# Root order in the closing of the scans, similarity kept in PSUM, gate exponential placed earlier with idle products, in a two-layer decoder kernel on one Trainium2 core

## The chip, the core and the metric

The kernel runs on one core of one Trainium2 chip. The metric is device time in microseconds (us) of one execution. The program is one launch with hand-written queues: every engine (TensorE or PE, VectorE or DVE, ScalarE or ACT, GpSimd or POOL, SyncE or SP) has its instructions in a fixed order, and semaphores tie them together.

## The reference, cut to what matters

`x` is 4 batches of 256 tokens of width 256. Six blocks follow each other, each added to its input and normalised over the width:

```
x = layernorm(x + mamba2(x))                       # layer 0, state-space mixer
x = layernorm(x + xattn(x, ctx))                   # layer 0
x = layernorm(x + mix(x) / sqrt(8) + bias)         # layer 0, feed-forward
x = layernorm(x + bi_mamba(x))                     # layer 1, scans in both directions
x = layernorm(x + rope_attention(x, ctx))          # layer 1, 16 heads
x = layernorm(x + experts(x))                      # layer 1, one of 8 experts per token

xattn:    kv  = ctx @ W_k.T + b_k;  out = x @ kv;  sim = out @ kv.T * 256**-0.5
          sim = (sim - mean(sim)) * rsqrt(var(sim) + 1e-6) * gamma + beta
          return softmax(sim)
bi_mamba: r = forward + backward + h;  r = layernorm(r) * g + b;  return r @ w_out + b_out
experts:  gate = sigmoid(slope * (score - center)), from projections of x
          the expert with the largest gate is picked; its low-rank product of x is
          weighted with the gate and added to (1 - gate) * x
```

`mean` and `var` of the similarity go over the 256 context positions of a token.

## The kernel before, in words

A batch is two tiles of 128 tokens; `x_tok` holds x by tokens, `x_feat` by features. Three places are touched.

**`middle`** (556 to 612 us) does both remaining blocks of layer 0 and the input projection of layer 1, batch by batch, with an order of steps written out by hand for each engine. For the similarity of batch b, TensorE (`similarity`, L170) fills one of two PSUM banks `ps_sim[:, b % 2]`, VectorE takes the statistics from there (`sim_stats`), GpSimd turns the variance into 1/sqrt (`root`, L297 and L300), and VectorE normalises (`sim_norm`) in two passes of two instructions: L359 subtracts the mean, multiplies by gamma and goes from PSUM to the SBUF tensor `sim`; L364 multiplies by the root and adds beta, from `sim` to `sim`. L367 takes the maximum, for ScalarE's exponentials. TensorE may refill the bank once the first pass has counted `sim_read`. GpSimd also adds the feed-forward bias to x (`add_bias`, L307), between the roots, and VectorE adds the feed-forward product (`add_ffn`, L384), on which TensorE's next product waits. Idle products (`keep_busy`, L200) stand between TensorE's steps.

**`bi_end`** (1112 to 1172 us) closes the two scans. TensorE multiplies by the output weights (`way_out(0)` to `way_out(3)`, L2016), VectorE sums and takes statistics (`sum_way`, L2182, L2170, L2171), GpSimd makes the root (L2003, L2006), VectorE scales (L2176), TensorE transposes (`turn_total`, L2033), ScalarE evacuates with gain and shift, and TensorE multiplies by the last weights (`last_out`, L2046). TensorE's order is way_out(0), (1), (2), turn_total(0), way_out(3), turn_kv, turn_total(1), fold(0), last_out(0), turn_total(2), last_out(1), fold(1), turn_total(3), last_out(2), fold(2), last_out(3), fold(3), and then four times turn_x and a fold. `fold` combines attention weights of one pair of heads; it needs the kv transposes (`turn_kv`, L2023) copied by ScalarE, which need the tables of VectorE (`prepare_kv`, last lines L2165 and L2166). VectorE has `scale(0, 0)` and then `prepare_kv` after the first two sums. GpSimd's queue begins with a wait for three table DMAs (`tables`, 48), adds the output bias to x for all four batches (L1997), which `add_last` (L2191) needs through `biased`, and then makes the eight roots: four of the sum (which = 0), four of x (which = 1). SP issues nine loads, and then one pair of raw weights for each of the first three folds.

**`rope_attention`** (from 1173 us) takes 16 steps over half the tokens and a pair of heads each. The last steps (1390 us to the end) interleave the last attention work with the experts: `turn_x` (L2410) and `expert_project` (L2418) by batches, VectorE's `score_experts`, ScalarE's `gate_exps` (L2613), VectorE's `pick_expert` (from L2725), TensorE's `turn_picked` (L2425), ScalarE's `keep_picked`, TensorE's `expert_out` (L2431), VectorE's `mix` (L2747) and `end_stats`, GpSimd's roots, VectorE's last scales and the output DMAs. The first two batches go through this as half 0, the others as half 1. `output(1, t, ...)` (L2501) sums the last pairs' products in four banks, among them `ps_q[0]`; `add_output` (L2796) adds them to x and counts `out_read`. On ScalarE `gate_exps(0)` stands after the loop of steps, behind the last `keep_turned` (L2604) and the last copy of the context (L2639). On VectorE `pick_expert(0)` stands ahead of the four `add_output(1, t)`, and the statistics of x behind them.

Of the kernel before, what the change touches and what calls it, by code (L numbers as in the profile page):

```python
# [19 lines left out]
P = 128  # L20
# [65 lines left out]
def middle(chip, h_feat, weights, name="md"):  # L86
# [10 lines left out]
    with ExitStack() as held:  # L97
# [31 lines left out]
        mix_made, mix_kept, sim_made, sim_read = sem("mix_made"), sem("mix_kept"), sem("sim_made"), sem("sim_read")  # L129
# [5 lines left out]
        with nc.Block() as block:  # L135
# [193 lines left out]
            def _(dve):  # L329
# [25 lines left out]
                def sim_norm(b):  # L355
                    dve.wait_ge(rstd_ready[SIM], b + 1)
                    for h in range(HALVES):
                        t = 2 * b + h
                        dve.scalar_tensor_tensor(out=sim[:, b, h, :], in0=ps_sim[:, b % 2, h, :], scalar=mean_var[:, SIM, t, 0:1],  # L359
                                                 in1=chip.xa_gamma[:, :], op0=ALU.subtract, op1=ALU.mult).then_inc(sim_read, 1)  # L360
                    for h in range(HALVES):
                        t = 2 * b + h
                        dve.wait_ge(sim_read, 2 * b + h + 1)
                        m = dve.scalar_tensor_tensor(out=sim[:, b, h, :], in0=sim[:, b, h, :], scalar=rstd[:, SIM, t:t + 1],  # L364
                                                     in1=chip.xa_beta[:, :], op0=ALU.mult, op1=ALU.add)
                    then_wait(m)
                    dve.tensor_reduce(minus_max[:, of_batch(b)], sim[:, b, :, :], AX.X, ALU.max,  # L367
                                      negate=True).then_inc(max_ready, 1)
# [1564 lines left out]
def bi_end(chip, name, raw, late, kept, tables_loaded):  # L1933
# [9 lines left out]
    with ExitStack() as held:  # L1943
# [31 lines left out]
        with nc.Block() as block:  # L1975
# [16 lines left out]
            @block.gpsimd  # L1992
            def _(pool):
                pool.wait_ge(tables, 48)
                for b in range(BATCH):
                    x = chip.x_tok[:, 2 * b:2 * b + 2, :]
                    pool.tensor_tensor(x, x, b_out[:, :].unsqueeze(1).to_broadcast([P, 2, D]), ALU.add).then_inc(biased, 1)  # L1997
                for which in range(2):
                    for b in range(BATCH):
                        n = which * BATCH + b  # L2000
                        two = slice(2 * b, 2 * b + 2)
                        pool.wait_ge(stats_ready, 2 * (n + 1))
                        pool.tensor_scalar(var_eps[:, which, two], mean_var[:, which, two, 1], LN_EPS, None,  # L2003
                                           ALU.add).then_inc(eps_added, 1)
                        pool.wait_ge(eps_added, n + 1)
                        pool.tensor_tensor(rstd[:, which, two], var_eps[:, which, two], chip.minus_half[:, 0:2],  # L2006
                                           ALU.pow).then_inc(rstd_ready, 1)

# [249 lines left out]
def rope_attention(chip, raw, late, name="ra"):  # L2258
# [6 lines left out]
    with ExitStack() as outer:  # L2265
# [12 lines left out]
        with ExitStack() as held:  # L2278
# [65 lines left out]
            with nc.Block() as block:  # L2344
# [52 lines left out]
                def _(pe):  # L2397
# [23 lines left out]

                    def turn_picked(half, bank):
                        pe.wait_ge(pick_ready, half + 1)
                        for t in range(4):
                            m = pe.transpose(bank[0:EX_ES + EX_E, t * P:(t + 1) * P], picked[:, 4 * half + t, :], chip.ident[:, :])  # L2425
                        m.then_inc(pick_turned, 1)
# [150 lines left out]
                    expert_out(1, ps_s[0])  # L2577
                    pe.wait_ge(t_kept, 4 * STEPS)
# [3 lines left out]
                    pe.wait_ge(out_read, 8)  # L2582
                    expert_project(2, in_two(ps_z[:, :]))
                    expert_project(3, ps_o)
                    turn_picked(1, ps_q[0])
# [4 lines left out]
                def _(act):  # L2590
# [37 lines left out]
                    for p in range(STEPS + 2):  # L2628
# [23 lines left out]
                        if p == STEPS - 1:  # L2652
                            write_feat(1, ps_o[:, :, :])
                        if back:
                            keep_turned(p - 1, 1, 0)
                    gate_exps(0)
# [338 lines left out]
```

## Time and profile before

| | |
|---|---|
| median of 3 runs | 1461.12 us (1457.78 to 1462.58) |
| the profiled execution | 1461.68 us, span of its instructions 1459.9 us |
| busy share of the span | PE 94%, PE weight loads 62%, DVE 75%, ACT 67%, POOL 54% |
| mean granted TensorE clock | 0.979 of full speed |
| DMA | 42.75 MB, 29 GB/s over the span |
| instructions | 23524 |

A row of a timeline has the start in us from the beginning of the span, the time from the first start to the last end of the instructions merged in it, the engine, the line of the kernel, the operation, output <- inputs with their shapes, how many instructions it merges, and in brackets the idle time of the engine ahead of it and who ended it. Instructions of one engine overlap a little, so a pair takes less than twice one. Matmuls are given with the size of the weights and of the moving operand. A clock of 1.00 is 2.4 GHz, 0.50 is 1.2 GHz.

### The profile page before, as it was taken

To read this page: it belongs to the slowest core of one execution; us is meant where nothing else is said; L and a number is where in the kernel's file an instruction comes from. 1 tells how busy PE (TensorE), PEld (TensorE's weight loads), DVE (VectorE), ACT (ScalarE), POOL (GpSimd) and SP (SyncE) were. 2 spreads that over 40 slices of the span, in tenths; PEclk is the share of its full clock that TensorE was granted. 3 is DMA by queue.
4 is the path that set the end of the run, shared out by engine and by line. 5 is a ranking of instruction groups with operands and counts; after the bars stand their busy time and mean duration, and the time that the engine had idled before them with its cause. 6 is when DMAs were issued, how large, how long until landed. Compare 5 with 4: busy or idle time off the path is not lost. (4 is left out here: it accounts for less than half of the span.)

```text
span 1459.9 us, 23524 instructions
## 1 busy us (share of the span) xinstructions
PE 1366.7 (94%) x7317; PEld 901.7 (62%) x7320; DVE 1098.9 (75%) x1771; ACT 975.0 (67%) x2060; POOL 787.6 (54%) x643
## 2 busy tenths in 40 slices
PE   6799999999999998896999999899998989999994
PEld 3587778777787774543555544555555855556663
DVE  5576666677666677596999988799996767876665
ACT  6777777766777762388998959799892335553442
POOL 5577878777787873302898960399895100000001
PEclk9899999999999999897999999999999999999998
DMA  7111111111111102001000000300001200000000
GB/s 277 35 37 31 34 36 36 29 37 30 36 36 29 36 14 72 2 0 65 1 1 1 1 1 0 133 0 1 0 1 36 81 8 1 1 1 1 1 1 29
DMA packets 19629, 42.75 MB, mean 29 GB/s; under 512 B 4604, under 2 KB 7876, under 8 KB 18788
## 3 DMA queue, kind: packets, MB, share of 16 engines
q1 hardware_dynamic: 19556, 41.83, 8.9%
q8 instruction: 39, 0.64, 0.2%
q14 instruction: 34, 0.28, 0.1%
HBM read 40.58 MB, written 1.05 MB: 29 GB/s over the span
## 5 line engine op out<-in xcount | busy, mean ns | idle before, releaser
L851 POOL TENSOR_TENSOR m2h_G<-m2h_G,m_cb 128x768 f32<-128x768 f32 x128 | 233.7, 1826 | 76.7 <-ACT m2h_G L893 76.6
L1053 DVE SCALAR_TENSOR_TENSOR m2h_conv<-m2h_ps_x,m_vec,m2h_conv 128x506 f32<-128x506 f32 (+2 forms) x192 | 143.1, 745 | 113.2 <-ACT m2h_conv L903 105.0
L893 ACT ACTIVATE m2h_G<-m2h_ps_diff,m_minus_cum_tok 128x256 f32<-128x256 f32 (+1 forms) x512 | 173.3, 422 | 31.6 <-PE m2h_ps_diff L969 30.9
L1694 POOL TENSOR_TENSOR fmr_state<-fmr_state,fmr_c_row 128x512 f32<-128x512 f32 x128 | 159.5, 1276 | 25.2 <-DVE fmr_state L1755 25.2
L1694 POOL TENSOR_TENSOR bmr_state<-bmr_state,bmr_c_row 128x512 f32<-128x512 f32 x128 | 159.7, 1277 | 22.8 <-DVE bmr_state L1755 22.8
L2364 POOL TENSOR_SCALAR rah_var_eps<-rah_mean_var 128x2 f32<-128x2 f32 x8 | 1.8, 228 | 267.8 <-DVE rah_mean_var L2678 267.8
L1814 PE MATMUL bmr_ps_y<-bmr_state,ident 128*128 128x512 f32 x256 | 126.7, 595 | 0.2
L1814 PE MATMUL fmr_ps_y<-fmr_state,ident 128*128 128x512 f32 x256 | 126.5, 594 | 0.2
L936 PE MATMUL m2h_ps_out<-m_wo,m2h_hidden 128*128 (+1 forms) x512 | 121.0, 379 | 0.1
L1755 DVE TENSOR_TENSOR_SCAN fmr_state<-fmr_decay,fmr_ps_inp 128x512 f32<-128x512 f32 x96 | 110.2, 1200 | 11.8 <-PE fmr_ps_inp L1802 8.7
L1755 DVE TENSOR_TENSOR_SCAN bmr_state<-bmr_decay,bmr_ps_inp 128x512 f32<-128x512 f32 x96 | 110.3, 1200 | 9.6 <-PE bmr_ps_inp L1802 6.2
L2604 ACT ACTIVATE late<-rah_ps_t 128x512 f32<-128x512 f32 x64 | 38.2, 597 | 110.6 <-PE rah_ps_t L2482 110.4
L936 PEld LDWEIGHTS m2h_ps_out<-m_wo,m2h_hidden 128*128 128x128 f32 x512 | 96.7, 189 | 15.7 <-DVE m2h_hidden L1043 0.5
L996 PE MATMUL m2h_ps_y<-m2h_G,m2h_xdt 128*64 128x256 f32 (+1 forms) x1024 | 100.8, 335 | 1.2 <-DVE m2h_xdt L1085 1.2
L996 PEld LDWEIGHTS m2h_ps_y<-m2h_G,m2h_xdt 128*64 128x64 f32 x1024 | 74.1, 136 | 35.5 <-issue 24.3
L840 POOL TENSOR_TENSOR m2h_w_low<-m_w,m2h_w_high 128x512 fp32r<-128x512 f32 x64 | 82.7, 1292 | 23.2 <-ACT m2h_w_high L875 22.7
L903 ACT ACTIVATE m2h_conv<-m2h_ps_x,m_vec 128x512 f32<-128x512 f32 x64 | 49.8, 777 | 59.7 <-PE m2h_ps_x L982 59.7
L1714 ACT ACTIVATE fmr_decay<-bm_dt,bm_A 128x510 f32<-128x510 f32 x128 | 84.8, 711 | 2.2 <-DVE fmr_state L1755 2.2
L1714 ACT ACTIVATE bmr_decay<-bm_dt,bm_A 128x510 f32<-128x510 f32 x128 | 84.8, 710 | 2.2 <-DVE bmr_state L1755 2.2
L834 POOL TENSOR_TENSOR m2h_squares<-m2h_squares,m2h_square 128x512 f32<-128x512 f32 x62 | 79.7, 1285 | 3.4 <-ACT m2h_square L880 3.4
L2781 DVE TENSOR_REDUCE rah_minus_max<-rah_ps_s 128x2 f32<-128x512 f32 x64 | 41.2, 686 | 49.8 <-PE rah_ps_s L2471 49.3
L1070 DVE SCALAR_TENSOR_TENSOR m2h_xs<-m2h_ps_x,m2h_conv 128x512 f32<-128x512 f32 x64 | 44.3, 692 | 42.7 <-ACT m2h_ps_x L910 42.7
(403 smaller groups left out, 3531.9 us busy)
## 6 DMA issues: line engine op xcount, KB each, us to landing
m_w<-in_m_w SPq DMA_DIRECT2D x64, 256.0 KB, 2.6
raw_w<-in_ra_w SPq DMA_DIRECT2D x8, 768.0 KB, 5.4
m_wo<-in_m_wo SPq DMA_DIRECT2D x1, 4096.0 KB, 16.8
m2s_factors<-in_L_ffn_factors SPq DMA_DIRECT2D x1, 2048.0 KB, 7.7
raw_w_r<-in_ra_w_r SPq DMA_DIRECT2D x8, 176.0 KB, 3.4
x_feat<-in_x_feat SPq DMA_DIRECT2D x1, 1024.0 KB, 4.8
x_tok<-in_x_tok SPq DMA_DIRECT2D x1, 1024.0 KB, 20.6
bm_w_xz<-in_fm_w_xz SPq DMA_DIRECT2D x1, 1024.0 KB, 5.6
```

Of the source, the lines that this page charges most:

```text
L834: pool.tensor_tensor(squares[:, :], squares[:, :], square[:, :], ALU.add).then_inc(square_added, 1)
L840: pool.tensor_tensor(w_parts[1][:, q, :], w[:, q, :], w_parts[0][:, q, :], ALU.subtract).then_inc(w_split, 1)
L851: pool.tensor_tensor(G[:, q, b, :, :], G[:, q, b, :, :], chip.m2_cb[:, 2 * half + b, :].unsqueeze(1).to_broadcast([P, 2, M2_BLOCKS]), ALU. ...
L893: e = act.activation(G[:, q, b, h, lo:hi], ps_diff[:, n % 2, lo:hi], ACT.Exp, bias=chip.m2_minus_cum_tok[:, 4 * half + 2 * b + j, h, bass. ...
L903: act.activation(conv[:, q, :, :].rearrange("p b t -> p (b t)"), ps_x[:, :], ACT.Identity, scale=vec[:, 3:4], bias=vec[:, 4:5]).then_inc(x ...
L936: m = pe.matmul(ps_out[:, t // 2, t % 2, :], hidden[:, q, t * P:(t + 1) * P], wo, start=False, stop=False)
L996: m = pe.matmul(ps_y[h * M2_P:(h + 1) * M2_P, b * SEQ + j * P:(b + 1) * SEQ], xdt[:, 2 * b + j, h, :], G[:, 1 - q, b, h, lo:hi], start=(j ...
L1053: m = dve.scalar_tensor_tensor(out=out, in0=ps_x[:, :].rearrange("p (b t) -> p b t", b=2)[:, :, 0:SEQ - back], scalar=chip.m2_vec[:, bass. ...
L1694: pool.tensor_tensor(state[:, j, :], state[:, j, :], c_row[:, S % 2, :], ALU.mult).then_inc(read_ready, 1)
L1714: act.activation(by_batch(decay[:, n % RING, :])[:, :, rest], by_batch(dt[:, c, tokens(S)])[:, :, rest], ACT.Exp, scale=A[:, S % BM_DS, c: ...
L1755: dve.tensor_tensor_scan(order(state[:, j, :]), order(decay[:, n % RING, :]), order(inp), 0.0, ALU.mult, ALU.add).then_inc(state_ready, 1)
L1814: pe.matmul(ps_y[:, c, :], chip.ident[:, :], state[:, j, :], start=False, stop=(S % BM_DS == LAST)).then_inc(added, 1)
```

## The change

In `middle`, the first pass of `sim_norm` writes back to PSUM, counting a new semaphore `sim_shifted`; the second pass goes from PSUM to SBUF and counts `sim_read`, which also stands ahead of the maximum now. In `bi_end`, GpSimd makes the four roots of the sum first, then waits for the tables and adds the bias four times, then makes the roots of x. In `rope_attention`, `gate_exps(0)` goes to step STEPS, ahead of `keep_turned(STEPS - 1, 1, 0)`; TensorE gets a function `keep_busy` that multiplies operands of the attention projection into `ps_q[0]` for nobody, called with 4, 16 and 8; and its wait for `out_read` 8 goes ahead of the first call.

```diff
@@ sim_norm in middle, DVE
-                        dve.scalar_tensor_tensor(out=sim[:, b, h, :], in0=ps_sim[:, b % 2, h, :], scalar=mean_var[:, SIM, t, 0:1],
-                                                 in1=chip.xa_gamma[:, :], op0=ALU.subtract, op1=ALU.mult).then_inc(sim_read, 1)
+                        dve.scalar_tensor_tensor(out=ps_sim[:, b % 2, h, :], in0=ps_sim[:, b % 2, h, :],
+                                                 scalar=mean_var[:, SIM, t, 0:1], in1=chip.xa_gamma[:, :],
+                                                 op0=ALU.subtract, op1=ALU.mult).then_inc(sim_shifted, 1)
                     for h in range(HALVES):
                         t = 2 * b + h
-                        dve.wait_ge(sim_read, 2 * b + h + 1)
-                        m = dve.scalar_tensor_tensor(out=sim[:, b, h, :], in0=sim[:, b, h, :], scalar=rstd[:, SIM, t:t + 1],
-                                                     in1=chip.xa_beta[:, :], op0=ALU.mult, op1=ALU.add)
-                    then_wait(m)
+                        dve.wait_ge(sim_shifted, 2 * b + h + 1)
+                        dve.scalar_tensor_tensor(out=sim[:, b, h, :], in0=ps_sim[:, b % 2, h, :], scalar=rstd[:, SIM, t:t + 1],
+                                                 in1=chip.xa_beta[:, :], op0=ALU.mult, op1=ALU.add).then_inc(sim_read, 1)
+                    dve.wait_ge(sim_read, 2 * b + 2)
@@ bi_end, POOL
-                pool.wait_ge(tables, 48)
-                for b in range(BATCH):
-                    x = chip.x_tok[:, 2 * b:2 * b + 2, :]
-                    pool.tensor_tensor(x, x, b_out[:, :].unsqueeze(1).to_broadcast([P, 2, D]), ALU.add).then_inc(biased, 1)
-                for which in range(2):
+                def roots(which):
                     for b in range(BATCH):
...
+                roots(0)
+                pool.wait_ge(tables, 48)
+                for b in range(BATCH):
+                    x = chip.x_tok[:, 2 * b:2 * b + 2, :]
+                    pool.tensor_tensor(x, x, b_out[:, :].unsqueeze(1).to_broadcast([P, 2, D]), ALU.add).then_inc(biased, 1)
+                roots(1)
@@ rope_attention, PE
+                    def keep_busy(count):
+
+                        for _ in range(count):
+                            pe.matmul(ps_q[0][:, :], M_parts[0][:, 0, 0, 0:P], x_parts[0][:, 0, 0:512], start=True, stop=True)
...
                     expert_out(1, ps_s[0])
+                    pe.wait_ge(out_read, 8)
+                    keep_busy(4)
                     pe.wait_ge(t_kept, 4 * STEPS)
                     turn_x(2, flat(ps_t[:, :, :]))
                     pe.wait_ge(c_kept, STEPS)
                     turn_x(3, ps_c[:, :])
-                    pe.wait_ge(out_read, 8)
                     expert_project(2, in_two(ps_z[:, :]))
                     expert_project(3, ps_o)
+                    keep_busy(16)
+                    pe.wait_ge(scored_ex, 2)
+                    keep_busy(8)
                     turn_picked(1, ps_q[0])
@@ rope_attention, ACT
                             write_feat(1, ps_o[:, :, :])
+                        if p == STEPS:
+                            gate_exps(0)
                         if back:
                             keep_turned(p - 1, 1, 0)
-                    gate_exps(0)
```

## Rows read from the trace of the kernel before

**Rows 1.** Busy time by stretch; columns: length, PE, PEld, DVE, ACT, POOL, clock, DMA, GB/s

```profile
556.00:612.00 56.00, 44.33 (x190) 26.04 (x188) 39.41 (x115) 16.74 (x41) 19.09 (x33) 0.91 0.14 47
...
1132.00:1172.00 40.00, 39.19 (x360) 32.61 (x358) 27.68 (x66) 15.49 (x27) 5.95 (x12) 1.00 0.23 74
```

**Rows 2.** Line L364 (ns, min/median/max), then the timelines of DVE and POOL

```profile
L364 DVE SCALAR_TENSOR_TENSOR md_sim<-md_sim,md_rstd,late x8: 474/480/1556, 565.0 to 584.2; 128x256 f32<-128x256 f32 x8
...
576.95 1.95 DVE L364 SCALAR_TENSOR_TENSOR md_sim<-md_sim,md_rstd,late 128x256 f32<-128x256 f32 x2
...
577.35 1.27 POOL L307 TENSOR_TENSOR x_tok<-x_tok,late 128x512 f32<-128x512 f32 x1
```

**Rows 3.** Line L1763 (ns, min/median/max), and DVE's timeline inside the bias additions

```profile
L1763 DVE TENSOR_TENSOR late<-late,bmr_ps_y x8: 661/682/689, 1018.5 to 1110.7; 128x512 f32<-128x512 f32 x8
...
1120.59 0.43 DVE L2170 BATCH_NORM_STATS2 bme_raw_stats<-late 128x6 f32<-128x256 f32 x1
```

**Rows 4.** Groups by line: busy us, mean ns of one, idle before

```profile
L1064 DVE SCALAR_TENSOR_TENSOR m2h_ps_y<-m2h_xs,m_d,m2h_ps_y 128x512 f32<-128x512 f32 x64 | 47.9, 748 | 0.0
```

**Rows 5.** Timeline of PE in the middle stage

```profile
587.21 3.75 PE L181 MATMUL md_ps_ff<-late,x_feat 128*128 128x256 f32 x8 [4.58 <-DVE x_tok L384]
```

**Rows 6.** Timelines of POOL, DVE and PE at the closing of the scans

```profile
1120.06 4.93 POOL L1997 TENSOR_TENSOR x_tok<-x_tok,bme_b_out 128x512 f32<-128x512 f32 x4 [10.62 <-DMA bme_b_out<-in_bm_b_out]
...
1126.16 0.74 DVE L2176 TENSOR_SCALAR late<-late,bme_mean_var,bme_rstd 128x256 f32<-128x256 f32 x2 [4.40 <-POOL bme_rstd L2006]
...
1129.64 0.68 DVE L2166 TENSOR_TENSOR ra_kv_tok<-ra_kv_tok,bme_crossed 128x512 f32<-128x512 f32 x1
...
1112.68 10.60 PE L2016 MATMUL bme_ps_out<-late 128*128 128x256 f32 x48 [2.06 <-PEq L50]
1126.95 0.65 PE L2033 MATMUL bme_ps_turn<-ident,late 128*128 128x128 f32 x4 [3.67 <-DVE late L2176]
1127.44 5.30 PE L2016 MATMUL bme_ps_out<-late 128*128 128x256 f32 x16
```

**Rows 7.** Timelines of DVE and POOL near 598 us

```profile
597.94 1.74 DVE L348 TENSOR_SCALAR x_tok<-x_tok,md_mean_var,md_rstd 128x256 f32<-128x256 f32 x2
...
597.94 1.27 POOL L307 TENSOR_TENSOR x_tok<-x_tok,late 128x512 f32<-128x512 f32 x1 [1.87 <-PE md_ps_turned L153]
```

**Rows 8.** Timelines of DVE, ACT and PE around the first pick

```profile
1423.04 0.18 DVE L2720 TENSOR_SCALAR rah_ex_score<-rah_ex_score 128x32 f32<-128x32 f32 x1
1429.79 0.18 DVE L2725 TENSOR_SCALAR rah_ex_gate<-rah_ex_gate 128x32 f32<-128x32 f32 x1 [6.57 <-ACT rah_ex_gate L2613]
...
1432.92 0.42 DVE L2796 TENSOR_TENSOR x_tok<-rah_ps_z,x_tok 128x256 f32<-128x256 f32 x1
1433.25 0.74 DVE L2672 BATCH_NORM_STATS2 rah_raw_stats<-x_tok 128x6 f32<-128x256 f32 x2
...
1424.88 0.60 ACT L2604 ACTIVATE late<-rah_ps_t 128x512 f32<-128x512 f32 x1 [3.59 <-PE rah_ps_t L2482]
...
1431.09 0.59 PE L2501 MATMUL rah_ps_z<-ra_N,raw_w 128*128 128x256 f32 x2
```

**Rows 9.** Timelines of PE and DVE in the last 30 us, and the chain of waits

```profile
1432.15 0.60 PE L2425 MATMUL rah_ps_s<-ident,rah_ex_picked 128*72 128x128 f32 x4 [0.47 <-DVE rah_ex_picked L2737]
1433.44 1.99 PE L2431 MATMUL rah_ps_s<-rah_ex_down,rah_ex_picked_t 72*128 72x256 f32 x8 [0.68 <-ACT rah_ex_picked_t L2617]
1436.65 0.63 PE L2410 MATMUL rah_ps_t<-ident,x_tok 128*128 128x128 f32 x4 [1.22 <-DVE x_tok L2683]
...
1447.11 1.07 PE L2425 MATMUL rah_ps_q<-ident,rah_ex_picked 128*72 128x128 f32 x4 [6.84 <-DVE rah_ex_picked L2737]
1448.86 2.07 PE L2431 MATMUL rah_ps_q<-rah_ex_down,rah_ex_picked_t 72*128 72x256 f32 x4 [0.68 <-ACT rah_ex_picked_t L2617]
...
1450.97 0.88 DVE L2747 SCALAR_TENSOR_TENSOR x_tok<-rah_ps_q,rah_ex_best,x_tok 128x256 f32<-128x256 f32 x2 [3.92 <-PE rah_ps_q L2431]
...
1381.31 2.98 PE rah_ps_q L2444 x12
```

More of the change, by code:

```diff
@@ L128, in middle @@
         feat_ready = [sem(f"feat_ready{n}") for n in range(3)]
-        mix_made, mix_kept, sim_made, sim_read = sem("mix_made"), sem("mix_kept"), sem("sim_made"), sem("sim_read")
+        mix_made, mix_kept, sim_made, sim_shifted, sim_read = (
+            sem("mix_made"), sem("mix_kept"), sem("sim_made"), sem("sim_shifted"), sem("sim_read"))
         max_ready, exp_ready, ff_made, ff_read = sem("max_ready"), sem("exp_ready"), sem("ff_made"), sem("ff_read")
```

## The prediction

> **What bounds the kernel now.** I first read the busy time by stage, then the timeline of each engine in the three stretches that the diff touches. The stages are chained by barriers, so each of the three edits is priced by what ends last in its own stretch. In the middle (556 to 612 us) VectorE is busy 39.4 of 56 us and TensorE's clock is 0.91, so part of it ran at 1.2 GHz instead of 2.4; from 1132 to 1172 us TensorE is busy 39.2 of 40 us and VectorE only 27.7 [rows 1]. So the first stretch is VectorE's, and the second is TensorE's once it has begun. The last 30 us are a chain from engine to engine.
>
> **Middle: the similarity stays in PSUM.** Now the second of two normalising instructions (L364) reads two SBUF tensors and writes SBUF. Six of its eight take about 0.48 us; the other two take up to 1.56 us, and the pair at 576.95 takes 1.95 us instead of the 0.87 us of an undisturbed pair (0.40 us from start to start, and 0.48). At 577.35 GpSimd begins a bias addition over SBUF that takes 1.27 us, and VectorE's second instruction gets no further until that is done. The same stands once more at 583.80 against an addition at 584.20 [rows 2]. After the change the instruction reads one tensor from PSUM and one from SBUF. The nearest rows for such a form beside a busy GpSimd are the eight additions of L1763, of which the last ones ran while GpSimd worked: none is above 0.69 us [rows 3]. So each of the two pairs sheds 1.95 - 0.87 = 1.08 us: **2.16 us**.
>
> What comes next under the addition is the maximum (L367), which reads SBUF alone. The nearest row is a statistics instruction with one SBUF input that ran inside GpSimd's additions at 1120.59 and took 0.43 us, the usual time [rows 3]; I take it that the maximum runs undisturbed too. If it were held to the addition's end, each pair would give back 0.8 us and the term would be 0.6 us. The Trainium skill (SBUF — State Buffer, Who interferes with whom) says that on this chip a tensor reduction never contends with GpSimd; by that the term is 2.16 us, and without it the 0.6 us would stand as an equal. No row of the trace before has this very pairing.
>
> Writing PSUM from VectorE: a form of 512 columns that writes PSUM takes 0.748 us (L1064), and the additions of L1763 0.68 us [rows 3, 4]. The difference, 0.07 us, is latency at the end of an instruction; in eight instructions at most 0.5 us, at least 0. I take 0, since the second half of a pair covers the first one's end. The semaphore that lets TensorE write the bank again now comes one instruction pair, 0.8 us, later. Behind it stand similarity(2) and (3) on TensorE; VectorE reads their result only after the whole work of the batch between, so that is covered; uncovered it would cost 0.8 us once.
>
> Is VectorE's time the stage's time? At 587.21 TensorE has waited 4.58 us for VectorE's addition (L384), and from there it is busy nearly throughout [rows 5]. Both collisions lie ahead of that, so all of the 2.16 us reach the end. The eight products at 587.21 take 3.75 us, at 1.2 GHz; at 2.4 GHz half, 1.9 us. The clock's fall may shift with the shorter wait: up to 1.9 us more gain, or as much loss if the next eight products run slow. I take 0.
>
> **Closing of the scans.** GpSimd waits until 1120.06 for the DMA of the bias row, adds it for 4.93 us, and only then makes the root for which VectorE has waited 4.40 us (until 1126.16). TensorE waits 3.67 us behind that, and then its clock is down: 48 products took 10.60 us (0.221 each), the next 16 took 5.30 (0.331) [rows 6]. After the change the root comes before the additions: VectorE goes on at 1121.8 and the transposes run as soon as way_out(2) ends, at 1123.3. Gone are the 3.67 us and 5.30 - 16 x 0.221 = 1.77 us: 5.44 us. The next waits: the kv transposes need VectorE's tables, ready at 1130.32 now and at 1125.9 then; way_out(3) ends at 1127.3, so they hold nothing. ScalarE's copy of kv moves along, and behind it TensorE is full until the end of the stage [rows 1]. **5.44 us.**
>
> The additions move. They start once root(0, 3) is made, which follows way_out(3) (1127.3) and VectorE's sums and statistics of two batches: near 1131.4, an estimate, and they end 4.9 us later. The first consumer, add_last(0), comes after the fold of pair 0, near 1135, the second near 1137, and each needs only its own addition: covered. Beside them now lies scale(0, 3), a form that collides: at 597.94 a pair took 1.74 us instead of 0.7 beside one addition [rows 7]. Here the additions stand back to back, so the pair may be held once (1.0 us) or twice (2.5 us). VectorE's free time, 12.3 of 40 us [rows 1], covers it; I take 0, and 2.5 us lost at the other end. GpSimd queues the four additions ahead of roots(1), whose first is wanted near 1137: 0.5 us of margin. The raw-weight DMAs on SP wait for n_made and only move forward with it.
>
> **Last stage: the gate exponential.** The scores are ready at 1423.22, but ScalarE has the exponential behind the last copies, and VectorE waits 6.57 us, until 1429.79. It then picks for 2.2 us, and the four output additions come after the products that ended at 1431.68; statistics start at 1433.25. ScalarE waits until 1424.88 for TensorE anyway, 1.66 us after the scores; its copy of 512 columns takes 0.60 us and the exponential has 32 columns, so it fits in and is free [rows 8]. After the change the pick lies in VectorE's idle time, the last output addition starts with the product's end at 1431.7, and the statistics 0.33 us later, at 1432.05. From there to the second pick VectorE waits for nothing but a GpSimd root that moves along: **1.20 us**.
>
> **Idle products.** The transposes at 1447.11 come after 6.84 us of idle TensorE and take 1.07 us; then 4 products take 2.07 us, and VectorE's mix starts at 1450.97, 3.86 us after the transposes. The first half's went 1.29 us from transposes to products, and eight of those took 1.99 us, so four 1.05: the mix could start after 2.34 us. **1.52 us**, if the clock stays at 2.4 GHz. The added products are of the form of L2444, of which twelve take 2.98 us, 0.25 each [rows 9]. The 16 and 8 take 6.0 us of the 6.84 us; the last 8 start at the scores, some 2.9 us before the pick ends (picking 2.2, one scale 0.7), and take 2.0 us: covered by 0.9 us. Uncovered, each costs 0.25 us. The 4 ahead of turn_x(2) take 1.0 us, where TensorE had waited 1.22 us for VectorE [rows 9]. Of that wait up to 0.6 us go, since the products before it move less than VectorE does; so turn_x(2) is at most 0.4 us late, and the chain goes by turn_x(3) behind it: 0. The moved wait for out_read is met before it is reached.
>
> **Sum.** 2.16 + 5.44 + 1.20 + 1.52 = 10.3 us. The profiled execution took 1461.68 us (span 1459.9 and 1.8 around it): 1451.4 us. The median of the runs is 0.56 us lower, which gives 1450.8; I predict 1451.1, between the two.
>
> **Rivals.**
> *The middle gives nothing* (the reduction is held in its turn, or the clock falls later and the next eight products run slow): for it speaks that no row has the pairing, against it the 0.43 us row. Gain 8.1 to 8.7: 1453.0 us. Chance 0.10.
> *The clock stays low under the idle products.* At 1.2 GHz the 24 take 12.0 us in a gap of 6.84, so the second transposes come 5.2 us late: 1456.3 us, with the 1.52 us kept. Against it: the eight products at 1433.44 take 1.99 us, the full rate, and the first 16 follow TensorE's last work without a gap. Chance 0.07.
> *The moved additions hold VectorE for two of them and TensorE waits for it:* 2.5 us back, 1453.6 us. Against it, VectorE's free time. Chance 0.06.
> *The exponential's new place doesn't do what it says:* the scores come after 1424.88, so that ScalarE holds the last copies, the context products and the whole end, microsecond for microsecond. The margin is 1.66 us; 2 us beyond it would give 1453.1 us. Chance 0.03.
> *Slower than before:* the idle products stand in TensorE's one queue ahead of the transposes that end the kernel. They have 6.84 us; slower by over 4.4 us begins where they take 6.84 + 10.3 + 4.4 = 21.5 us, 0.90 us each instead of 0.25. That would take a low clock and a reload of the weights that doesn't overlap; the same form's 0.25 us with changing weights speaks against it. At 0.90 us: 1465.8 us. Chance 0.02.
> *More gain:* the middle's 1.2 GHz stretch vanishes: 1449.2 us. Chance 0.05.
> *The forecast:* 0.67.
>
> The range goes from 1447.0 (the extra gain and 2 us, by which the runs of the kernel before differ from their middle) to 1456.5 (the clock rival). This kernel's time can be told from no change by about 0.3%, 4.4 us: faster 0.93, same 0.05, slower 0.02.
>
> **What would show it.** L364's slowest near 0.5 us; VectorE's wait ahead of L2176 gone and way_out(3) near 3.6 us; the gate's exponential near 1415.7 (1423.2 less the first two gains) with no longer wait of ScalarE behind it; the final transposes near 0.6 us and the mix 2.4 us after them. The forecast is wrong if the fold of pair 0 starts less than 6.5 us earlier than now (1134.8), or if the idle products' last one ends after the pick.

## Result and profile after

The changed kernel took 1453.46 us (median of 6 runs, 1450.87 to 1454.64), beside 1460.26 us (1457.78 to 1462.58) for the kernel before: ratio 0.9953, 95% interval 0.994 to 0.9967. It is faster, by 6.8 us; 10.3 were predicted. The profiled execution took 1453.53 us (span 1451.7, 1459.9 before), 8.2 us less: that of the kernel before, at 1461.68 us, was 1.4 us above its median. A second measurement of the same kernel (e5 below) gave 1451.88 us and 0.9937 (0.9924 to 0.995). The prediction's 10.3 us are 0.993: outside the first interval, inside the second.

To see where the time went I cut both profiles at the same instructions. Each number is the distance between two starts, but the middle ends with the end of its last product, and the attention with the end of its last output product:

```
us                                    before    after   difference
start to the middle's first product   558.00   558.99      +0.99
middle                                 53.50    50.88      -2.62
scans                                 501.18   502.87      +1.69
closing, to the fold of pair 0         22.14    18.08      -4.06
fold to the attention                  38.43    38.42      -0.01
attention to the last output product  258.43   256.86      -1.57
to the second picked transposes        15.43    14.32      -1.11
to the second mix                       3.86     2.48      -1.38
to the end                              8.93     8.80      -0.13
```

Three entries stand where the change touches nothing: the scans lost 1.69 us, the attention gained 1.57, the start lost 0.99 (over all profiles of this study it lies between 557.05 and 559.72 us, whatever the edit). The scans' distance runs from the middle's last product to the closing's first, with their setup. The closing gained less than the 5.44 us of the prediction. The fold of pair 0 started at 1130.82 us, 4.0 us earlier than the 1134.82 before; the prediction had said that it would be wrong if this was less than 6.5 us.

**Middle.** The line's group, then the timelines of VectorE, GpSimd and TensorE, after:

```profile
L366 DVE SCALAR_TENSOR_TENSOR md_sim<-md_ps_sim,md_rstd,late x8: 472/473/473, 566.0 to 584.1; 128x256 f32<-128x256 f32 x8
...
577.93 0.86 DVE L366 SCALAR_TENSOR_TENSOR md_sim<-md_ps_sim,md_rstd,late 128x256 f32<-128x256 f32 x2
578.83 0.69 DVE L369 TENSOR_REDUCE md_minus_max<-md_sim 128x2 f32<-128x512 f32 x1
...
591.42 2.36 DVE L349 TENSOR_SCALAR x_tok<-x_tok,md_mean_var,md_rstd 128x256 f32<-128x256 f32 x4
...
578.33 1.27 POOL L308 TENSOR_TENSOR x_tok<-x_tok,late 128x512 f32<-128x512 f32 x1
...
586.02 3.75 PE L182 MATMUL md_ps_ff<-late,x_feat 128*128 128x256 f32 x8 [3.73 <-DVE x_tok L386]
```

The pair that took 1.95 us [rows 2] takes 0.86, and the slowest of the eight 473 ns. The maximum at 578.83 lies wholly inside the addition at 578.33 and takes 0.69 us, as it does elsewhere: it was not held. The trace agrees here with what the prediction cited (the Trainium skill, SBUF — State Buffer, Who interferes with whom: a tensor reduction does not contend with GpSimd). TensorE's wait is down from 4.58 us [rows 5] to 3.73; the eight products behind it still take 3.75 us, at 1.2 GHz.

**Scans.** TensorE's timeline in the forward scan, after:

```profile
771.16 0.39 PE L1790 MATMUL fmr_ps_b<-bm_bc_parts,sel 96*128 96x512 bf16 x1 [0.49 <-DVE fmr_state L1757]
...
773.55 0.63 PE L1804 MATMUL fmr_ps_inp<-ident,raw_w 128*128 128x128 f32 x4 [1.79 <-DVE fmr_state L1757]
774.02 1.48 PE L1814 MATMUL fmr_ps_y<-bm_xi,bm_diag_skip 128*128 128x512 f32 x2
775.29 1.91 PE L1816 MATMUL fmr_ps_y<-fmr_state,ident 128*128 128x512 f32 x2
```

and the kernel before at the same instructions:

```profile
775.17 0.63 PE L1802 MATMUL fmr_ps_inp<-ident,raw_w 128*128 128x128 f32 x4 [1.79 <-DVE fmr_state L1755]
775.64 1.02 PE L1812 MATMUL fmr_ps_y<-bm_xi,bm_diag_skip 128*128 128x512 f32 x2
776.50 1.02 PE L1814 MATMUL fmr_ps_y<-fmr_state,ident 128*128 128x512 f32 x2
```

The wait is the same 1.79 us in both. Behind it two products take 1.02 us before and 1.91 after. The windows of after at this place, and at the start of the closing (columns as in [rows 1]):

```profile
774.00:778.00 4.00, 4.00 (x11) 2.10 (x10) 2.88 (x4) 3.52 (x7) 3.21 (x3) 0.57 0.00 0
1112.00:1116.00 4.00, 3.26 (x8) 2.70 (x9) 0.00 (x0) 0.00 (x0) 0.00 (x0) 0.57 0.36 101
```

A granted clock of 0.57 of full speed over a window is 1.2 GHz for most of it. Every profile of this study has 17 us at 1.2 GHz in the setup of the scans (667 to 684 us before). Apart from that the kernel before has no stretch at the low clock in its scans; after has one.

**Closing.** Timelines of TensorE, GpSimd and VectorE, after:

```profile
1112.74 12.10 PE L2021 MATMUL bme_ps_out<-late 128*128 128x256 f32 x48 [2.07 <-PEq L50]
1124.68 0.60 PE L2038 MATMUL bme_ps_turn<-ident,late 128*128 128x128 f32 x4
1125.11 3.62 PE L2021 MATMUL bme_ps_out<-late 128*128 128x256 f32 x16
...
1119.96 0.23 POOL L2001 TENSOR_SCALAR bme_var_eps<-bme_mean_var 128x2 f32<-128x2 f32 x1 [10.47 <-DVE bme_mean_var L2176]
1132.76 5.00 POOL L2011 TENSOR_TENSOR x_tok<-x_tok,bme_b_out 128x512 f32<-128x512 f32 x4
...
1123.24 0.70 DVE L2181 TENSOR_SCALAR late<-late,bme_mean_var,bme_rstd 128x256 f32<-128x256 f32 x2
1135.13 2.78 DVE L2181 TENSOR_SCALAR late<-late,bme_mean_var,bme_rstd 128x256 f32<-128x256 f32 x2
```

Against [rows 6]: the transposes' wait of 3.67 us and VectorE's of 4.40 are gone, and 16 products take 3.62 us instead of 5.30. But the 48 products ahead take 12.10 us instead of 10.60, since in this profile a low stretch falls on them. Scale(0, 3), at 1135.13, is held by two additions for 2.78 us, with no wait of TensorE behind it.

**Last stage.** Timelines of ScalarE, VectorE and TensorE, after:

```profile
1417.67 0.23 ACT L2627 ACTIVATE rah_ex_gate<-rah_ex_score 128x32 f32<-128x32 f32 x1 [1.97 <-DVE rah_ex_score L2735]
1419.30 0.60 ACT L2618 ACTIVATE late<-rah_ps_t 128x512 f32<-128x512 f32 x1 [1.40 <-PE rah_ps_t L2492]
...
1417.93 0.18 DVE L2740 TENSOR_SCALAR rah_ex_gate<-rah_ex_gate 128x32 f32<-128x32 f32 x1 [0.30 <-ACT rah_ex_gate L2627]
...
1442.90 0.88 DVE L2762 SCALAR_TENSOR_TENSOR x_tok<-rah_ps_q,rah_ex_best,x_tok 128x256 f32<-128x256 f32 x2 [2.54 <-ACT x_tok L2639]
...
1428.86 1.26 PE L2430 MATMUL rah_ps_q<-ra_x_high,ra_M_high 128*128 128x512 f32 x4
1433.33 3.92 PE L2430 MATMUL rah_ps_q<-ra_x_high,ra_M_high 128*128 128x512 f32 x16
1437.66 2.11 PE L2430 MATMUL rah_ps_q<-ra_x_high,ra_M_high 128*128 128x512 f32 x8 [0.41 <-DVE rah_ex_score L2735]
1440.42 0.63 PE L2435 MATMUL rah_ps_q<-ident,rah_ex_picked 128*72 128x128 f32 x4 [0.66 <-DVE rah_ex_picked L2752]
1441.74 1.13 PE L2441 MATMUL rah_ps_q<-rah_ex_down,rah_ex_picked_t 72*128 72x256 f32 x4 [0.68 <-ACT rah_ex_picked_t L2631]
```

VectorE's wait for the gate is 0.30 us instead of 6.57 [rows 8], and ScalarE still waits 1.40 us for TensorE behind the exponential. The idle products end 0.66 us before the pick is there; transposes and products take 0.63 and 1.13 us instead of 1.07 and 2.07 [rows 9]. The second mix now waits last for ScalarE (L2639), not for TensorE.

### The profile page after: what moved, and what is told of

Its sections match the earlier page's. It is cut to its first block and busy times, and to the rows that moved or that the text cites. A ratio compares the mean times of both kernels' runs of the same rounds, so it can differ in the third digit from the quotient of the medians.

```text
span 1451.7 us, 23582 instructions
## 1 busy us (share of the span) xinstructions
PE 1371.9 (95%) x7348; PEld 905.8 (62%) x7348; DVE 1098.6 (76%) x1771; ACT 975.5 (67%) x2060; POOL 787.7 (54%) x643
```

## Experiments

Every edit is shown against the kernel named. A ratio is to the kernel before, measured on the same chip.

**One part at a time.** e1, e2 and e3 are the kernel before with one part of the change, e4 with the whole of the last stage. The edits are hunks of the diff above.

```diff
 # e1_middle
-    dve.scalar_tensor_tensor(out=sim[:, b, h, :], in0=ps_sim[:, b % 2, h, :], ...
+    dve.scalar_tensor_tensor(out=ps_sim[:, b % 2, h, :], in0=ps_sim[:, b % 2, h, :], ...
```

> Only the similarity's part of the change, on the kernel before. Theory (the collision with GpSimd's bias addition is what is removed, and the stage's time is VectorE's): both slow pairs of the second normalising pass fall from 1.95 to about 0.86 us, and the middle stage, from the first statistics to the end of the last product of the input projection, is 53.5 us in the profile of the kernel before and becomes 50.9 to 51.4; total 2.2 to 2.6 us less than before. Rival (the maximum or a later step is held in turn, or a low-clock stretch eats it): the stage stays above 52.5 and the total within 1 us of before.

1459.58 us (12 runs), 0.9994 (0.9982 to 1.0006): no measurable gain, where 2.2 to 2.6 us were expected, though its profile has a middle of 50.55 us, 2.95 less than before. The scans took 502.92 us, 1.74 more. A window in the scans of e1, then TensorE and GpSimd in its closing:

```profile
773.00:778.00 5.00, 4.98 (x14) 2.73 (x15) 3.78 (x4) 3.99 (x7) 3.69 (x3) 0.66 0.00 0
...
1112.24 10.60 PE L2018 MATMUL bme_ps_out<-late 128*128 128x256 f32 x48 [2.07 <-PEq L50]
1124.78 0.66 PE L2035 MATMUL bme_ps_turn<-ident,late 128*128 128x128 f32 x4 [1.94 <-DVE late L2178]
...
1117.87 4.95 POOL L1999 TENSOR_TENSOR x_tok<-x_tok,bme_b_out 128x512 f32<-128x512 f32 x4 [8.88 <-DMA bme_b_out<-in_bm_b_out]
```

The low stretch stands where after has it, and it accounts for the scans' 1.74 us. So the collision's 2.16 us are won in their stage, and the scans give 1.74 us back by a clock that falls where nothing was edited. This does not explain the median, though. The profiled run of e1, at 1458.26 us, is 3.4 us below the profiled run of before, because two more stages are shorter in it without an edit: the attention by 1.57 us, as in after, and the closing by 1.72. In the closing GpSimd's additions, which wait for the DMA of the bias row, start 5.63 us after the first product instead of 7.38 [rows 6], and TensorE's wait behind them is 1.94 us instead of 3.67. One profile is one draw; the 12 runs of e1 lie between 1456.02 and 1463.9 us.

```diff
 # e2_roots
-    for which in range(2):
+    def roots(which):
...
+    roots(0)
     pool.wait_ge(tables, 48)
...
+    roots(1)
```

> Only the order of roots and bias additions. Theory (the wait is worth 3.67 us wherever the clock stands, and the 1.77 us of slow products beyond it only when no low-clock stretch falls on the same products): first product of the stage to first product of the fold 22.1 us before, 16.7 us if the clock stays at 2.4 GHz from the start, about 18.1 if a low stretch of 3.4 us falls into the first 48 products as it did after the change; total 4.0 to 5.4 us less than before, and the time of its runs goes with their mean clock. Rival (the reordering itself brings the low stretch to the stage's start each time): always 18.1 and 4.0 us.

1455.82 us (9 runs), 0.9968 (0.9955 to 0.9981). The closing took 16.57 us instead of 22.14, 5.57 less (5.44 predicted), and the scans 501.17, as before. TensorE's timeline of e2:

```profile
1114.14 10.60 PE L2019 MATMUL bme_ps_out<-late 128*128 128x256 f32 x48 [2.06 <-PEq L50]
1124.58 0.60 PE L2036 MATMUL bme_ps_turn<-ident,late 128*128 128x128 f32 x4
1125.02 3.62 PE L2019 MATMUL bme_ps_out<-late 128*128 128x256 f32 x16
```

Against the profile of before the closing's term is right, and after's 18.08 us are not of the new order's making: it is the same order here. But 22.14 us is not a fixed price of the old order either. It took 22.13 us in e3, and 20.42, 20.46 and 20.66 in e1, e4 and e7, none of which edits the closing: in e1 the bias row landed sooner, in e4 no low stretch falls into the closing, and in e7 it falls on the 48 products, with a wait of 2.11 us behind them. The new order took 16.57 us in six profiles and 18.07 to 18.26 in three (after, e6, e12). So the reordering is worth 2.2 to 5.6 us, as the clock and the DMA fall, and with it the time no longer hangs on when the row lands.

```diff
 # e3_gate
+    if p == STEPS:
+        gate_exps(0)
...
-    gate_exps(0)
```

> Only the gate exponential forward, no idle products. Theory: from the last output product's end to the second half's pick 1.1 to 1.2 us less than before, TensorE's clock still down at the second transposes (1.07 us for four), mix 3.8 us after them; total 1.1 us less. Rival (the exponential holds ScalarE's last copies): the last output products come later against the steps before them, no gain.

1459.9 us (12 runs), 0.9995 (0.9983 to 1.0007). The expected 1.1 us less is within the interval, and not shown. From the last output product to the second transposes it is 14.75 us, 0.68 less than before instead of the 1.20 predicted. TensorE's timeline of e3:

```profile
1436.11 1.09 PE L2410 MATMUL rah_ps_t<-ident,x_tok 128*128 128x128 f32 x4 [0.84 <-DVE x_tok L2684]
1438.01 1.73 PE L2418 MATMUL rah_ps_z<-rah_ex_weights,x_feat 128*128 128x136 f32 x8
...
1446.90 1.07 PE L2425 MATMUL rah_ps_q<-ident,rah_ex_picked 128*72 128x128 f32 x4 [6.24 <-DVE rah_ex_picked L2738]
```

turn_x(2) took 1.09 us here and 0.63 before [rows 9]: a stretch at 1.2 GHz between 1435 and 1440 us lies on the products of the second pick's chain. The profile of before, which has no low stretch there, is the exception: with its last stage unedited the distance is 15.43 us in before, but 15.8 in e1 and e7 and 16.8 in e2, all with such a stretch.

```diff
 # e4_gate_idle: e3 and
+    pe.wait_ge(out_read, 8)
+    keep_busy(4)
...
+    keep_busy(16)
+    pe.wait_ge(scored_ex, 2)
+    keep_busy(8)
```

> The gate exponential forward with the idle products, nothing else. Theory: as e3, and the second transposes take 0.63 us, the mix starts 2.4 to 2.5 us after them; 2.5 us less than before, 1.4 less than e3. Rival (the idle products hold the transposes): the last idle product ends after the pick and the gain on e3 is gone.

1457.94 us (12 runs), 0.9983 (0.9972 to 0.9994). The last output product is followed by the second transposes after 14.33 us (1.10 less than before) and by the mix after 2.48 more (1.38 less). The two edits together gain 2.48 us of the predicted 2.72. The low stretch of e3 is gone, as in every profile of this study with the idle products. By their place it is the 4 products ahead of turn_x(2) that keep the clock up there, and so the exponential's gain; I had priced them at nothing, and they were not tried without the other 24.

The ratios of e1, e2 and e4 multiply to 0.9945, between the two of after. In microseconds they are 0.9, 4.7 and 2.5, where the prediction had 2.16, 5.44 and 2.72. The middle is short by most of its share, but e1's interval reaches from 0.9 us slower to 2.6 us faster, so that the medians alone do not show it short.

**The whole again, and without idle products.** e5 is the changed kernel itself; e6 is it without keep_busy in the last stage (e4's lines taken out).

> The changed kernel once more, nothing edited. Theory (where the clock falls depends on when a pause comes, and the middle's shorter time puts the pause of the forward scan near 772 us in a bad place): the scans' stretch, from the middle's last product to the first product of the closing, takes 502.9 us again, against 501.2 in the four profiles of kernels with the old middle; the closing up to the fold takes 16.6 or 18.1 us. Rival (chance): the scans' stretch is 501.2 in this profile.

> The changed kernel without the idle products of the last stage (and with the wait for out_read where it was). Theory: the clock is down at the last transposes and the mix starts 3.87 us after them; from the last output product to the second transposes 14.3 to 14.8 us; total 1.4 to 2.0 us more than the changed kernel. Rival (the idle products bring nothing, since the clock would stay up by the shorter stage): mix after 2.5 us without them.

e5: 1451.88 us (5 runs), 0.9937 (0.9924 to 0.995). Its profile has the closing's 48 products at full speed:

```profile
1113.29 10.60 PE L2021 MATMUL bme_ps_out<-late 128*128 128x256 f32 x48 [2.07 <-PEq L50]
```

Its closing is 16.57 us, and otherwise it matches after's profile within 0.6 us a stage. So where the low stretch falls changes between two executions of one kernel. The expectation holds: the scans take 502.9 us again. In the six runs of after the time goes with the mean granted clock: 1450.87 us at 0.985, 1451.77 at 0.984, 1453.4 and 1453.5 at 0.983, 1454.3 and 1454.6 at 0.982. But it is not the mean alone: e5 has a run of 1452.63 us at 0.982, 1.7 to 2.0 us below after's two at that mean.

e6: 1455.33 us (5 runs), 0.9961 (0.9948 to 0.9974), and from the second transposes to the mix again 3.86 us. Beside e5, on the same chip, the idle products are worth 3.45 us by the medians, more than the 1.4 to 2.0 expected. The two distances behind the last output product account for 0.52 and 1.38 of it; in the rest is the closing, 18.21 us in e6's profile against 16.57, where the products of both are the same and the idle ones come later; nothing shows that these are the reason.

**Without the additions.** e7 is the kernel before without the four feed-forward bias additions of the middle, so its output lacks that bias. e8 is the changed kernel without the four output-bias additions of the closing, and lacks that one.

```diff
 # e7_no_ff_bias
-    pool.tensor_tensor(both, both, chip.ff_bias..., ALU.add).then_inc(biased, 1)
+    pool.memset(scrap[:, b:b + 1], 0.0).then_inc(biased, 1)
 # e8_no_out_bias
-    pool.tensor_tensor(x, x, b_out..., ALU.add).then_inc(biased, 1)
+    pool.memset(scrap[:, b:b + 1], 0.0).then_inc(biased, 1)
```

> The kernel before, with the four additions of the feed-forward bias on GpSimd left out (a small memset in their place, so the bias is missing from x). The similarity stays in SBUF. Theory (collision): all eight instructions of the second pass take about 0.48 us, and the middle takes 50.5 to 51.2 us instead of 53.5. Rival (the two slow pairs come from something else, such as their own operands): they stay at 1.95 us.

> The changed kernel with the four additions of the output bias on GpSimd left out (small memsets in their place, so that bias is missing from x). Theory (their collision with VectorE's scale(0, 3), 2.78 us for a pair instead of 0.7, is hidden): the pair takes 0.7 us, and the stretch from the fold's first product to the attention's first stays 38.4 us; total as the changed kernel within 1 us. Rival: that stretch gets 0.5 us or more shorter.

e7: 1458.46 us (12 runs), 0.9977 (0.9969 to 0.9986). Its middle took 50.46 us, with the instruction in its old form; the line's group of e7, and a window of its backward scan:

```profile
L365 DVE SCALAR_TENSOR_TENSOR md_sim<-md_sim,md_rstd,late x8: 474/478/480, 565.9 to 584.0; 128x256 f32<-128x256 f32 x8
...
1022.00:1027.00 5.00, 4.52 (x13) 2.64 (x14) 3.88 (x5) 4.08 (x7) 3.73 (x3) 0.66 0.01 3
```

This settles two points. The 1.56 us instructions were the additions' doing: without them the old form is never above 480 ns. And what makes the clock fall in the scans is not the form that writes PSUM: e7 doesn't have it, has a short middle, and takes 502.92 us for its scans. It speaks against a third: e7 pays the scans' 1.74 us as e1 does, and yet is 3.4 us faster by its ratio (2.0 to 4.5). So that stretch alone is not why e1 shows no gain; that stays open.

e8: 1452.41 us (5 runs), 0.9944 (0.9931 to 0.9957), against 0.9937 for e5 beside it. VectorE's scale(0, 3) in e8:

```profile
1133.36 0.73 DVE L2182 TENSOR_SCALAR late<-late,bme_mean_var,bme_rstd 128x256 f32<-128x256 f32 x2
```

Here it takes 0.73 us, in after 2.78. From the fold to the attention it is 38.43 us without the additions and 38.42 with them, so the collision of 2.05 us is hidden whole, as the prediction took it.

**Filling TensorE's pauses.** All four are the changed kernel with further idle products. A product is repeated into a buffer that it fills anyway.

```diff
 # e9_scan_pause, in spread_c (e12_pause_placed: S == BM_DS + 1)
-    pe.matmul(ps_c[:, :], sel[...], bc_parts[:, tokens(S)], start=True, stop=True).then_inc(c_made, 1)
+    for _ in range(7 if S == BM_DS else 1):
+        m = pe.matmul(ps_c[:, :], sel[...], bc_parts[:, tokens(S)], start=True, stop=True)
+    m.then_inc(c_made, 1)
 # e10_warm_ffn
-    keep_busy(2)
+    keep_busy(14)
 # e11_all: e9, e10 and, at the end of the backward scan,
+    for _ in range(3):
+        pe.matmul(ps_b[:, :], sel[:, 0, :], bc_parts[:, 0:HALF_TOK], start=True, stop=True)
```

> The changed kernel; in each scan, where the second half of the tokens begins, TensorE repeats the product that spreads c six times more (same operands, same bank, same result) ahead of the 1.79 us in which it waits for VectorE. Theory (the 1.7 us that every kernel with a shorter middle loses in the scans come from this pause: the clock falls in one of the two): no low-clock stretch at 773 or 1022 us, scans' stretch 501.2 us instead of 502.9; total 1.7 us less than the changed kernel. Rival (the loss has another cause, or the repeated products hold the spread of c back): the stretch stays at 502.9 or grows.

> The changed kernel with 14 idle products instead of 2 ahead of the second feed-forward product in the middle, where TensorE waits 3.73 us for VectorE. Theory (VectorE has only 0.32 us of waiting behind these products, so a full clock brings little): the eight products take 2.0 us instead of 3.75, the middle gets 0.3 to 1.0 us shorter. Rival (the clock matters as much as its product's time, 1.75 us, or the idle products come late and hold the stage): 1.5 us or more shorter, or longer than now.

> Both edits, and three idle products behind the last addition of the backward scan (into the bank of b, read by nobody any more), ahead of the barrier at the closing. Theory: scans 501.2 us, middle as e10, the closing's stretch up to the fold 16.6 us in its profile as in the better half of the profiles so far; total 2 to 3.5 us less than the changed kernel, and the best of all. Rival: a low-clock stretch appears at another pause and takes it back.

> As e9, with the repeated products one state later: in e9 they stood a state ahead of the pause (at 1018.6, the pause followed at 1026.1) and only held VectorE up. Now they lie in the pause itself. Theory (the pause is where the clock falls): none of the two scans has a low-clock stretch behind it, the scans' stretch is 501.2 to 501.5 us instead of 502.9, and the total is 1.5 us less than the changed kernel. Rival (the loss of 1.7 us has another cause): 502.9 or more.

e9: 1456.51 us (6 runs), 0.9959 (0.9946 to 0.9973), scans 507.10 us. I had put the products one state too early. Timelines of TensorE and VectorE in e9:

```profile
1018.58 1.67 PE L1796 MATMUL bmr_ps_c<-bm_bc_parts,sel 96*128 96x512 bf16 x7
1027.88 1.01 PE L1806 MATMUL bmr_ps_inp<-ident,bm_z_fm 128*128 128x128 f32 x4 [1.79 <-DVE bmr_state L1757]
...
1020.73 1.22 DVE L1757 TENSOR_TENSOR_SCAN bmr_state<-bmr_decay,bmr_ps_inp 128x512 f32<-128x512 f32 x1 [1.38 <-PE bmr_ps_inp L1806]
```

The products delay VectorE by 1.38 us and leave the pause of 1.79 us behind them as it was. The low clock stands behind both pauses here (775.4 to 778.8 and 1028.0 to 1031.4 us). The run says nothing on the theory that filling the pause helps, only that such products hold VectorE up where it is next in line.

e10: 1451.39 us (5 runs), 0.9937 (0.9923 to 0.995), no different from e5. TensorE's timeline of e10:

```profile
581.05 3.21 PE L201 MATMUL md_ps_mix<-md_zeros 128*64 128x512 bf16 x14
585.41 1.97 PE L182 MATMUL md_ps_ff<-late,x_feat 128*128 128x256 f32 x8 [1.15 <-DVE x_tok L386]
591.76 0.66 PE L154 MATMUL md_ps_turned<-ident,x_tok 128*128 128x128 f32 x4 [2.38 <-DVE x_tok L349]
592.25 3.44 PE L182 MATMUL md_ps_ff<-late,x_feat 128*128 128x256 f32 x8
```

The eight products now take 1.97 us instead of 3.75, and the middle took 52.46 us instead of 50.88. TensorE only came sooner to its next wait for VectorE, 2.38 us, and the clock fell there: the next eight took 3.44 us, where after has 1.97. My theory, which expected a shorter middle, missed. The rival's outcome, a longer middle, came, but not for its reason: the idle products end 1.15 us before the product that they stand ahead of.

e11: 1459.28 us (12 runs), 0.9983 (0.9972 to 0.9994), slower than e5's kernel. My theory, 2 to 3.5 us less, missed. The distance of the scans gives a balance of all three. With a low stretch at 1.7 us, e10's 504.62 us are 501.2 and two stretches (612.9 to 616.3 and 776.7 to 780.2 us). E9's 507.10 are 501.2, its two stretches and a rest of 2.5 for the misplaced products; e11's 505.51 are 501.2, one stretch (613.3 to 616.7) and a rest of 2.6 for them. In e11 no low stretch follows either pause, though both are as long as before. The three products at the end of the backward scan show nothing: the closing takes 16.57 us in e10 without them as well. And e11's profiled run, 1456.04 us, is one of its fast ones; what makes its median 3.2 us longer was not found.

e12: 1451.99 us (5 runs, 1451.3 to 1452.13), 0.9934 (0.992 to 0.9948). TensorE's timeline of e12, and the window:

```profile
771.28 1.67 PE L1796 MATMUL fmr_ps_c<-bm_bc_parts,sel 96*128 96x512 bf16 x7
773.45 0.63 PE L1806 MATMUL fmr_ps_inp<-ident,raw_w 128*128 128x128 f32 x4 [0.49 <-DVE fmr_state L1757]
773.91 1.02 PE L1816 MATMUL fmr_ps_y<-bm_xi,bm_diag_skip 128*128 128x512 f32 x2
...
773.00:779.00 6.00, 5.55 (x22) 3.18 (x23) 5.25 (x6) 5.16 (x9) 5.02 (x4) 1.00 0.00 0
```

The pause is 0.49 us instead of 1.79, the products behind it take 1.02 us again, no low stretch is left in the scans, and they took 501.21 us, as before. So in this one profile the scans lose nothing with the pause filled, where all six with a short middle and unedited scans lose 1.7 us. The total doesn't get shorter by it: the expected 1.5 us less did not come, as 0.9934 and 0.9937 can't be told apart. The profiled span is 1450.2 us, with a closing of 18.26 because a low stretch fell on the 48 products.

## Why the prediction was partly right

It said faster, gave a range that holds the time, and had too large a gain: 10.3 us against 6.8 and 9.2 in the two measurements (0.0063 of 1460 is 9.2).

- **Middle, 2.16 us:** the mechanism is right, and so are the zeros for PSUM's latency and the maximum. The stage gained 2.62 us in after and 2.95 in e1, more than the two pairs shed; its stretch at 1.2 GHz also got shorter, from 10.2 us to 6.8 in after and 3.4 in e1, which the sum took as 0. The scales at 591.42 now meet an addition and take 2.36 us for four, a new collision that the prediction did not have; what it costs was not tried by itself.
- **Closing, 5.44 us:** e2 has 5.57. After's own profile has 4.06, since a low stretch fell on the 48 products (12.10 us instead of 10.60). Neither part of the term is a constant: the wait priced at 3.67 us is 1.94 in e1, where the bias row landed sooner, and the 1.77 us of slow products are absent in e4, whose closing is unedited.
- **Exponential, 1.20 us:** 1.11 in after, but 0.68 in e3, without the idle products.
- **Idle products, 1.52 us:** 1.38. The mix comes 2.48 us after the transposes (2.34 forecast), for which ScalarE's shrink (L2639) is last. They take 0.25 to 0.32 us each (16 in 3.92, 8 in 2.11, 4 in 1.26), and the rival of a low clock under them did not occur. What the prediction missed is their second use, above.
- **The step that failed:** "The clock's fall may shift ... I take 0". The sum took the clock's shifts as zero, and only inside the middle did it ask for them; the closing's 1.77 us were booked as if the low stretch had no other place to go. A middle 2.3 to 3.0 us shorter came with a fall of the clock at an unchanged pause some 165 or 410 us later: the six profiles with the short middle and unedited scans (after, e1, e5, e6, e7, e8) have 502.87 to 502.98 us for them, and the four with the old middle (before, e2, e3, e4) 501.14 to 501.18. That takes 1.7 of the middle's gain in the stage table. In some profiles (after, e6, e12) another 1.5 to 1.7 us go in the closing. Against these the attention gained 1.57 us (a stretch at 1182 to 1187 us is gone), which was not forecast either and does not belong to one edit: e3 lacks it, e1, e2, e4 and e7 have it. So part of what lies between 10.3 and 9.2 or 6.8 us is such shifts, and part is the spread of the runs; the runs don't part the two.

Three things stay open. Why the clock falls at that pause with a shorter middle was not found; the runs show only where it falls, that e7's other way to a short middle goes with it too, and that it did not fall in the one profile with the pause filled. The length of the middle doesn't settle it alone: with 52.4 us the clock falls at one pause in e10 and at none in e11. Why e1's median gains so little, where e7's gains 3.4 us, is open. And the spread between runs of one kernel has no cause shown here.

## What to carry to other kernels

Price an edit from the row in which its stage waits, but before adding the prices up list the stretches at the low clock and TensorE's pauses in the stages behind it: time saved earlier can come back as products at half speed where nobody edited, and one profile has only one placement of these stretches. Before a wait is booked as the gain of an edit, compare the stage in other profiles that leave it unedited: here the same closing took from 20.4 to 22.1 us. Idle products pay where they end before the result that TensorE waits for; where VectorE is next in line for TensorE's own result, they cost their length.

## What the runs showed of the hardware

- The same pause of 1.79 us in the scans (it recurs, in the forward and the backward scan) was nowhere followed by 1.2 GHz in the four profiles with the old middle, and at one of its places in the six with the short one; two products behind it took 1.02 us in the one case and 1.91 in the other. In e9 it was followed by 1.2 GHz at both places.
- Two GpSimd additions back to back hold a pair of VectorE instructions for both: 2.78 us at 1135.13, where one addition made 1.74 [rows 7] and none 0.73 (e8).
- Writing a 256-column result to PSUM and reading it back costs VectorE next to nothing: the pass that writes it takes 480 ns in the median, where the one to SBUF took 475, and the pass that reads it 473, where the SBUF form without a collision takes 474 to 480.
- The wait for one small DMA, the bias row of the closing, is not the same in each execution: the additions that need it began 7.38 us after the stage's first product in the kernel before and 5.63 in e1, with the same code there.
